# Eleven of 32 columns fetched on TensorE in all seven passes of a graph network

**Profile.** One profiled execution on the slowest core, in us unless ns is written; L12 is line 12 of the kernel. 1 busy time (PEld: TensorE's weight loads), 2 busy tenths in 40 slices (PEclk: granted clock), 3 DMA queues, 4 the chain that ended last, 5 costly groups with the idle time before them and its releaser, 6 DMA issues. The chain is left out here.

```text
span 3334.4 us, 68832 instructions
## 1 busy us (share of the span) xinstructions
PE 2513.2 (75%) x25562; PEld 2236.3 (67%) x25562; DVE 2518.6 (76%) x7627; ACT 1095.4 (33%) x2260; POOL 2339.9 (70%) x2305
## 2 busy tenths in 40 slices
PE   6988559998488888568887588885789882598851
PEld 5867528997258877368776387775388882598741
DVE  5988669997258888668889568887768775778767
ACT  0000020010154554245553355552424432044332
POOL 6777737777547777677776577776377776677773
PEclk9989759999699888789888699897699995699975
DMA  6877713552238888368887288884178772578741
GB/s 214 302 259 253 211 30 96 167 161 70 60 133 291 291 287 278 89 228 286 289 286 234 75 281 293 290 291 154 17 245 258 232 224 57 140 249 250 226 140 28
DMA packets 305726, 664.13 MB, mean 199 GB/s; under 512 B 114185, under 2 KB 123219, under 8 KB 295250
## 3 DMA queue, kind: packets, MB, share of 16 engines
q1 hardware_dynamic: 224158, 572.91, 49.3%
q0 software_dynamic: 73408, 74.25, 11.4%
q10 hardware_dynamic: 7924, 14.13, 1.1%
HBM read 470.86 MB, written 190.21 MB: 198 GB/s over the span
## 5 line engine op out<-in xcount | busy, mean ns | idle before, releaser
L632 POOL DMA_INDIRECT ringG<-tab,src_i x1703 | 1720.4, 1010 | 567.2 <-issue 514.8
L1476 PE MATMUL ps<-big 128*128 128x192 bf16 (+1 forms) x22620 | 2056.8, 251 | 3.9 <-DVE big L930 3.9
L1476 PEld LDWEIGHTS ps<-big 128*128 128x128 bf16 x22620 | 1946.7, 100 | 32.2 <-issue 14.6
L961 DVE SCALAR_TENSOR_TENSOR ringG<-ringG,same 128x64 f32<-128x64 f32 x2075 | 584.3, 282 | 91.0 <-DMA ringG<-tab,src_i 43.0
L1476 PE MATMUL ps<-opener,big 128*128 128x448 bf16 (+1 forms) x455 | 210.8, 490 | 314.1 <-ACT big L716 222.5
L930 DVE TENSOR_SCALAR big<-src_hot_b,node_f 128x1280 bf16<-128x1280 int16 (+1 forms) x633 | 352.2, 579 | 46.5 <-PE ps L1476 30.4
L930 DVE TENSOR_SCALAR big<-big,node_f 128x1280 bf16<-128x1280 int16 (+1 forms) x641 | 354.6, 575 | 41.0 <-PE ps L1476 34.9
L632 POOL DMA_INDIRECT ringG<-in_x,src_i x286 | 301.3, 1054 | 102.0 <-issue 84.8
L961 DVE SCALAR_TENSOR_TENSOR ringQ<-ringQ,same 128x64 f32<-128x64 f32 x1245 | 348.3, 280 | 7.7
L1476 PEld LDWEIGHTS ps<-opener,big 128*128 128x128 bf16 x455 | 55.0, 121 | 414.1 <-ACT big L716 288.8
L1068 DVE SCALAR_TENSOR_TENSOR ringG<-ringG,expo 128x65 f32<-128x65 f32 x830 | 239.1, 288 | 101.3 <-ACT ringG L760 22.7
(11 more groups left out here) (233 smaller groups left out, 1936.8 us busy)
## 6 DMA issues: line engine op xcount, KB each, us to landing
big<-kept SPq DMA_DIRECT2D x195, 960.0 KB
big<-kept SPq DMA_DIRECT2D x65, 1280.0 KB
sums<-ringG SPq DMA_DIRECT2D x260, 256.0 KB, 3.5
ringE<-ef_mix SPq DMA_DIRECT2D x156, 256.0 KB
ringQ<-q_at_start SPq DMA_DIRECT2D x156, 256.0 KB, 4.4
kept<-big SPq DMA_DIRECT2D x39, 960.0 KB, 6.4
sums_w<-ringG SPq DMA_DIRECT2D x104, 264.0 KB, 2.3
ringG<-tab,src_i POOLq DMA_INDIRECT x1703
```

The costliest lines, as they stand in the source:

```text
L632: return pool.indirect_dma_start(out=out_ap, out_offset=None, in_=table, in_offset=bass.IndirectOffsetOnAxis(ap=index, axis=0))
L961: return v.scalar_tensor_tensor(now, before if u == 0 else source[:, (u - 1) * D:u * D], same[:, c:c + 1], now, ALU.mult, ALU.add)
L1476: mm = pe.matmul(ps[:, b, 0:256 + n] if wide else ps[:, b, to:to + n], hot[t][:, u * P:(u + 1) * P], opener[:, 0:256 + n] if wide else spl ...
```

**Timings so far.**

| what | value |
|---|---|
| time, median of 3 runs | 3335.95 us |
| profiled execution: time, span | 3336.22 us, 3334.4 us |
| TensorE products busy | 2513.2 us (75%) |
| TensorE weight loads busy | 2236.3 us (67%) |
| VectorE busy | 2518.6 us (76%) |
| ScalarE busy | 1095.4 us (33%) |
| GpSimd busy | 2339.9 us (70%) |
| mean granted TensorE clock | 0.851 |
| HBM read, written | 470.86 MB, 190.21 MB |

**Reference program.**

```python
agg = jax.ops.segment_sum(x[src], dst, num_segments=N)          # passes 0 and 1
...
for l in range(3):                                              # passes 2, 3 and 4
    cat = jnp.concatenate([h[src], h[dst], edge_features], axis=-1)
    m = jax.nn.relu(cat @ msg_W1[l] + msg_b1[l]) @ msg_W2[l] + msg_b2[l]
    agg = jax.ops.segment_sum(m, dst, num_segments=n_nodes)
    h = _gru_cell(agg, h, ...)
...
e = jax.nn.leaky_relu(alpha_s[src] + alpha_d[dst], 0.2)         # passes 5 and 6
w = jnp.exp(e - segment_max(e, dst)[dst])
out = segment_sum((w / z[dst])[:, None] * h[src], dst)
```

**Patch.**

- All passes fetch (3, 3, 3, 2) = 11 columns on TensorE; before, (3, 2, 3, 2) = 10 in all but pass 1. A one-hot tile of ten columns (128 x 1280) becomes one of 11 (128 x 1408), and six PSUM banks are used instead of five; the edge products, and the counting products in pass 0, have two banks in place of three.
- Pass 0: ScalarE makes 4 of 25 tiles per trip, VectorE 21 (before 25). The 13 stored tiles have 11 columns.
- Pass 1: 13 tiles are loaded, VectorE makes 12 (before 25).
- Message passes: 10 loaded, 6 by ScalarE, 9 by VectorE (before 13, 4 and 8).
- Attention passes: 13 loaded, 12 by VectorE, as before.
- To make room in SBUF, the tiles that don't fit, the eviction buffer and scratch share other buffers. In message passes the loads of the starts wait for the table's split. PE's trip loop in message passes is no longer unrolled by three.

```diff
-KEPT_HOT, GIN_HOT = (3, 2, 3, 2), (3, 3, 3, 2)
-FED, LENT = (4, 3, 3, 3), (1, 1, 1, 1)
-FIRST_FED = 2
-PASSES = ([Pass(0, KEPT_HOT), Pass(1, GIN_HOT)] + [Pass(2 + l, KEPT_HOT, D, FED, LENT) for l in range(NLAYER)]
-          + [Pass(5 + l, KEPT_HOT, WG, FED) for l in range(2)])
+HOT = (3, 3, 3, 2)
+KEPT = (4, 3, 3, 3)
+FIRST_FED = 1
+PASSES = ([Pass(0, HOT, lent=(1, 1, 1, 1)), Pass(1, HOT, fed=KEPT)]
+          + [Pass(2 + l, HOT, fed=(3, 3, 2, 2), lent=(2, 1, 2, 1)) for l in range(NLAYER)]
+          + [Pass(5 + l, HOT, WG, fed=KEPT) for l in range(2)])
...
-EDGE_OPEN, EBANK = 1, 5
+EBANK = 6
...
-            far = beyond.bitcast(BF16)[:, 0:FAR * size].rearrange("p (t e) -> p t e", t=FAR)
+            home = (edge_side[:, UMAX * 3 * D:] if way.k == 0 else nodes[:] if 2 <= way.k < 5 else beyond)
+            far = home[:, 0:FAR * size // 2].bitcast(BF16).rearrange("p (t e) -> p t e", t=FAR)
...
-                sp.dma_start(fed_tiles(q), kept[q][i * P:(i + 1) * P]).then_inc(hot_fed[q], 16)
+                n = way.fed[q]
+                sp.dma_start(first_tiles(q, n), kept[q][i * P:(i + 1) * P, 0:n * way.u * P]).then_inc(hot_fed[q], 16)
...
+            feed_unit(1, 0)
             sp.wait_ge(split_ready, 2)
+            feed_unit(1, 1)
...
                 feed_unit(2 + l, 0)
                 sp.wait_ge(q_scattered, 16 * NT * (l + 1))
+                sp.wait_ge(split_ready, 3 + l)
...
-                    v.tensor_tensor(rows, rows, ps[:, EBANK + g % 3, :], ALU.add).then_inc(edge_added, 1)
+                    v.tensor_tensor(rows, rows, ps[:, EBANK + g % 2, :], ALU.add).then_inc(edge_added, 1)
...
-                    bank = 5 + t % 3
+                    bank = 6 + t % 2
...
-                with pe.Fori(0, (TRIPS - 1) // 3) as r:
-                    for x in range(3):
-                        at = looped(r, 3, x + 1)
-                        for q in range(len(TILES)):
-                            fetch_piece(k, at, q, False)
-                            g = 4 * x + q + 2
-                            edge_products(l, g % ERING, g % 3, r * 48 + 16 * (loads + g // ERING + 1),
-                                          r * 12 + (EDGE_OPEN + l * NG + g - 2))
+                with pe.Fori(1, TRIPS) as i:
+                    for q in range(len(TILES)):
+                        fetch_piece(k, trip_of(i), q, False)
+                        edge_products(l, (q + 2) % ERING, q % 2, i * 16 + 16 * (loads + (q + 2) // ERING),
+                                      i * GROUPS + (l * NG + q + 1 - GROUPS))
```

More of the change, by code:

```diff
@@ L115 @@
 TILES = [range(0, 7), range(7, 13), range(13, 19), range(19, NT)]
-KEPT_HOT, GIN_HOT = (3, 2, 3, 2), (3, 3, 3, 2)
-FED, LENT = (4, 3, 3, 3), (1, 1, 1, 1)
-FIRST_FED = 2
-PASSES = ([Pass(0, KEPT_HOT), Pass(1, GIN_HOT)] + [Pass(2 + l, KEPT_HOT, D, FED, LENT) for l in range(NLAYER)]
-          + [Pass(5 + l, KEPT_HOT, WG, FED) for l in range(2)])
+HOT = (3, 3, 3, 2)
[4 more added lines that the diff above has]
+          + [Pass(5 + l, HOT, WG, fed=KEPT) for l in range(2)])
+LENT_BEFORE = [sum(any(way.lent) for way in PASSES[:k]) for k in range(len(PASSES))]
 HOT_SETS = sorted({way.hot for way in PASSES}, reverse=True)
@@ L198, in build @@
         first_d = dram("first_d", (NP + 1, 1))
-        kept = [dram(f"kept{q}", (TRIPS * P, FED[q] * sum(KEPT_HOT) * P), BF16) for q in range(len(TILES))]
+        kept = [dram(f"kept{q}", (TRIPS * P, KEPT[q] * sum(HOT) * P), BF16) for q in range(len(TILES))]
         ef_mix = dram("ef_mix", (len(COMBOS) * EF, L * P), BF16)
@@ L214, in build @@
         xN = sb("xN", [P, NT, D])
-        yN = sb("yN", [P, NT, W])
-        gN = sb("gN", [P, NT, WG])
+        nodes = sb("nodes", [P, NT * (W + WG)])
+        yN = nodes[:, 0:NT * W].rearrange("p (t d) -> p t d", t=NT)
+        gN = nodes[:, NT * W:].rearrange("p (t d) -> p t d", t=NT)
         ringG = sb("ringG", [P, RING, COLS * WG])
-        ringQ = sb("ringQ", [P, QRING, COLS * D])
-        ringE = sb("ringE", [P, ERING, COLS * P], BF16)
+        edge_side = sb("edge_side", [P, UMAX * 3 * D + FAR * UMAX * P // 2])
+        ringQ = edge_side[:, 0:QRING * COLS * D].rearrange("p (s n) -> p s n", s=QRING)
+        ringE = edge_side[:, QRING * COLS * D:][:, 0:ERING * COLS * P // 2].bitcast(BF16).rearrange(
+            "p (s n) -> p s n", s=ERING)
         src_hot_b = sb("src_hot_b", [P, UMAX * P], I16)
@@ L302, in hot_of, with first_tiles @@
             near = big[:, 0:5 * NP].bitcast(BF16)[:, 0:fit * size].rearrange("p (t e) -> p t e", t=fit)
-            far = beyond.bitcast(BF16)[:, 0:FAR * size].rearrange("p (t e) -> p t e", t=FAR)
+            home = (edge_side[:, UMAX * 3 * D:] if way.k == 0 else nodes[:] if 2 <= way.k < 5 else beyond)
+            far = home[:, 0:FAR * size // 2].bitcast(BF16).rearrange("p (t e) -> p t e", t=FAR)
             return [near[:, t] if t < fit else far[:, t - fit] for t in range(NT)]
-        def fed_tiles(q):
-            size = sum(KEPT_HOT) * P
-            return big[:, 0:5 * NP].bitcast(BF16)[:, TILES[q].start * size:(TILES[q].start + FED[q]) * size]
+        def first_tiles(q, n):
+            size = sum(HOT) * P
+            return big[:, 0:5 * NP].bitcast(BF16)[:, TILES[q].start * size:(TILES[q].start + n) * size]
         def parts_of(way):
             if way.k == 0:
-                home = ringQ[:].rearrange("p s n -> p (s n)")
+                home = edge_side[:]
             elif 2 <= way.k < 5:
@@ L320, in rest_of @@
         def rest_of(way):
-            home = yN[:].rearrange("p t d -> p (t d)") if 2 <= way.k < 5 else ringQ[:].rearrange("p s n -> p (s n)")
+            home = edge_side[:]
             return home[:, 0:NT * way.width].rearrange("p (t d) -> p t d", d=way.width)
-        ef_raw = [ringQ[:].rearrange("p s n -> p (s n)")[:, n * EIGHTH:(n + 1) * EIGHTH] for n in range(2)]
-        ef_parts = ringE[:].rearrange("p s n -> p (s n)")[:, 0:3 * EIGHTH].rearrange("p (k n) -> p k n", k=3)
+        ef_raw = [edge_side[:, n * EIGHTH:(n + 1) * EIGHTH] for n in range(2)]
+        ef_parts = ringE.rearrange("p s n -> p (s n)")[:, 0:3 * EIGHTH].rearrange("p (k n) -> p k n", k=3)
         src_hot = [FM[7][:, 2496:2496 + UMAX * P // 2].bitcast(I16), src_hot_b[:]]
-        zeros = gN[:].rearrange("p t d -> p (t d)")[:, 0:2 * L]
-        dst_i = gN[:].rearrange("p t d -> p (t d)")[:, 2 * L:3 * L - 14].bitcast(I32)
+        zeros = gN.rearrange("p t d -> p (t d)")[:, 0:2 * L]
+        dst_i = gN.rearrange("p t d -> p (t d)")[:, 2 * L:3 * L - 14].bitcast(I32)
         dst_tail = ad_e[:].rearrange("p l o -> p (l o)")[:, 0:14].bitcast(I32)
@@ L516, in keep_piece @@
                 sp.wait_ge(hot_ready, len(TILES) * i + q + 1)
-                sp.dma_start(kept[q][i * P:(i + 1) * P], fed_tiles(q)).then_inc(hot_kept[q], 16)
+                sp.dma_start(kept[q][i * P:(i + 1) * P], first_tiles(q, KEPT[q])).then_inc(hot_kept[q], 16)
             def feed_piece(k, i, q):
@@ L727, in make_lent @@
                 if i == 0:
-                    if q == 0:
+                    if q == 0 and k == 0:
+                        act.wait_ge(split_ready, 1)
+                    elif q == 0:
                         act.wait_ge(bank_done, BANKS_BEFORE[k])
@@ L1009, in message_trip @@
                         start_piece(k, ahead, j)
-                    v.wait_ge(edge_added, EDGE_OPEN + l * NG + g + 1)
+                    v.wait_ge(edge_added, l * NG + g + 1)
                     v.tensor_tensor(rows, rows, q, ALU.add).then_inc(edge_summed, 1)
@@ L1127, in _ @@
             v.memset(zeros, 0.0).then_inc(zero_made, 1)
-            v.sem_inc(edge_added, EDGE_OPEN)
             link(v.memset(zero_row[:], 0.0))
@@ L1332, in _ @@
                 k = 5 + l
-                split_table(k, gN[:])
+                split_table(k, gN)
                 make_unit(k, 0)
@@ L1466, in fetch_piece @@
                 if way.lent[q]:
-                    pe.wait_ge(lent_ready, at(len(TILES), (k - 2) * TRIPS * len(TILES) + q + 1))
+                    pe.wait_ge(lent_ready, at(len(TILES), LENT_BEFORE[k] * TRIPS * len(TILES) + q + 1))
                 for t in TILES[q]:
@@ L1482, in fetch_piece, with trip_of @@
                     mm.then_inc(hot_used, 1)
-            def fixed(i):
+            def trip_of(i):
                 return lambda times, plus: i * times + plus
-            def looped(i, step=1, plus_i=0):
-                return lambda times, plus: i * (times * step) + (times * plus_i + plus)
             def fetch_unit(k, at, first=False):
@@ L1507, in single @@
                 def single(g):
-                    edge_products(l, g % ERING, g % 3, 16 * (loads + g // ERING + 1),
-                                  EDGE_OPEN + l * NG + g - 2 if l * NG + g > 2 else None)
+                    edge_products(l, g % ERING, g % 2, 16 * (loads + g // ERING + 1), l * NG + g - 1 if g >= 2 else None)
                 for g in range(2):
                     single(g)
-                fetch_unit(k, fixed(0), True)
```

(31 more changed lines are left out.)

**Outcome.** New time over old: 0.9853, so faster.

The changed kernel takes 3286.46 us (median of 4 runs, 3284.39 to 3288.82), the kernel before 3334.92 us in the same comparison: a ratio of 0.9853, 95% interval 0.9838 to 0.9868. That is 48.5 us less, where 10 us more was forecast. The profiled execution's span went from 3334.4 to 3285.2 us.

A forecast was written before the change was run, and what follows sets the result against it. GpSimd's gathers were taken to bound the attention passes, a loop through ScalarE's eviction, TensorE and VectorE the message passes. 3336 - 33.5 + 31 + 8 = about 3342 us, shaded up to 3345, range 3303 to 3388.

The forecast's parts named there:

- -33.5 us for the attention passes: Attention passes: one column less per trip takes 13 gathers from each of two passes, 2 x 13 x 1.29 us, all on the path.
- +31 us for the message passes: Message passes: the eleventh column lengthens the loop by 0.8 us net a trip, over 39 trips; saved gathers don't shorten them.
- 0 for the second pass: Second pass: it keeps its 11 columns and its gathers, and loading tiles relieves only VectorE, so 0 us.
- +8 us for the first pass: First pass: TensorE and VectorE pace each other, two PSUM banks replace three, ScalarE takes over four tiles; 8 us longer.
- The strongest way to the other side: TensorE's rate holds through the first piece, message passes cost nothing more, only the attention gain stays: 3303 us; faster 0.33.
- The loop that was named: Message passes: ScalarE's eviction releases TensorE after 4.60 us idle; first piece, VectorE's second addition and four groups lead to the next.
- 1.6 us of added work per trip: Message passes: 0.8 us for seven more products, about 0.5 for a sixth eviction, 0.3 for longer tiles in three groups.
- half of what a steady clock would give back: Message passes: 1.5 us a trip return if TensorE idles less and holds 85 in place of 110 ns a product; half taken.
- where 0.8 was forecast: Message passes, TensorE's first piece: seven more products at 110 ns add 0.8 us to the loop.
- The sixth eviction: Message passes, the loop through ScalarE's eviction: one more eviction adds about 0.5 us, judged by an opener's 0.56 us.
- the delay by ScalarE's six tiles: Message passes: ScalarE's six tiles can delay the eviction; for this the total was shaded up from about 3342 to 3345 us.

**Why the prediction was wrong.**

Forecast were 3345 us, 10 us more, in a range from 3303 to 3388; measured were 3286.46 us, 48.5 us less. Of the forecast's terms the largest, -33.5 us for the attention passes, was right. Three were not: +31 us for the message passes (measured -2.3), 0 for the second pass (-13.0) and +8 us for the first pass (-0.2). The strongest way to the other side that was named, message passes that cost nothing more, at 3303 us, came nearest; of the 16.5 us that are left to it, 13.0 lie in the second pass.

**Attention passes, forecast -33.5 us: right.** The sum was 26 gathers at 1.29 us, and the two passes became 34.3 us shorter. That the number of gathers sets them is shown: with one spare gather per trip put back on GpSimd, and TensorE still fetching 11 columns, they took 381.2 and 379.2 us in place of 364.6 and 363.7 us. This is the main cause of the measured outcome, 34.3 of 48.5 us. It rested on waits that TensorE still had to fill, and few of these are left (from 2480 to 2720 us its products are busy 239.53 of 240 us after the change), so a twelfth column can't be priced in the same way; no run tried one.

**Second pass, forecast 0: wrong, -13.0 us.** The step that failed was that its 21 gathers per trip stay, and loading tiles relieves only VectorE. The count stayed, but each gather became shorter: 1063 ns on average before, 1011 ns after (from 520 to 840 us; over the pass's 273 gathers 1058 and 1015 ns, 12 us). GpSimd was what the pass waited for: between its gathers it waited for almost nothing but its own issue, 70.1 of 71.9 us before and 74.1 of 74.4 us after. VectorE's compares lengthen the gathers. With 13 compares per trip put beside the loaded tiles, gathers took 1056 ns and the pass 372.1 us; with as much VectorE time in sums over one operand, 1009 ns and 361.1 us. The Trainium skill says on its page "SBUF — State Buffer", under "Who interferes with whom", that VectorE and GpSimd share a pair of ports, that `tensor_scalar` can enter modes that hold it when its operands allow, and that `tensor_reduce` never contends on trn2. Both runs agree with that, at 1056 and 1009 ns; that these compares ran in such a mode, no run shows. Before the change the row was there to be read: 29 to 30 gathers per 40 us through most of the second pass, 30 to 32 in the message and attention passes.

**Message passes, forecast +31 us: wrong, -2.3 us.** The loop that was named, from ScalarE's eviction through TensorE's first piece and VectorE's groups back to the eviction, is there, and the eleventh column does cost in it: leaving out 23 of its 25 products per trip made the three passes 32.2 us shorter. The forecast put 1.6 us of added work per trip against 0.75 us, half of what a steady clock would give back because TensorE idles less, and so came to 0.8 us in each of 39 trips. Two steps of this failed.

The first is the size of the added work: 0.7 us were measured, not 1.6. At a granted clock of 1.00 a trip takes 27.4 us with ten columns (the kernel before, with two banks and the loop over one trip) and 28.1 us with eleven. From the first product to the edge products it is 6.75 us with ten and 7.33 us with eleven, 0.58 us where 0.8 was forecast. The sixth eviction, put at 0.5 us, adds nothing on the path: from the start of VectorE's second addition to TensorE's first product it is 1.78 us with five evictions (2089.97 to 2091.75 us) and with six (2104.16 to 2105.94 us). The same two times show nothing of the delay by ScalarE's six tiles for which the forecast was shaded up; with the old split of the tiles the message passes differed by 2.9 us in sum.

The second is where the clock's return comes from. The change to two banks was counted as a loss, and only in the first pass, and the loop that is no longer unrolled was not counted. Both are gains. Put alone into the kernel before, with ten columns, they made the message passes 29.4 us shorter (1208.1 to 1178.7 us in sum); the rest of the change then gives 27.1 us back (to 1205.8 us). That 29.4 us over 39 trips are 0.75 us, just what the forecast took for the clock, is luck. The cause is another one, and the trips gained more: from the third to the twelfth they took 29.3 us on average before and 27.4 us in the last two of these passes. The sum over the passes is less because GpSimd's 286 gathers then set their end.

How two banks gain is read from TensorE's waits. With three banks TensorE ran ahead and then waited once per trip, about 5 us (10 waits, 50.2 us in all, from 1475 to 1775 us), for the eviction; its granted clock was 0.91 on average there, and the first piece behind the wait ran at up to 110 ns a product against 85 ns. With two banks it waits for VectorE ahead of the edge products, in the same stretch at most 1.2 us each time, and 1.4 us ahead of the first product. With two banks and the loop over one trip the clock was 1.00, the first piece ran at 85 ns (61 products in 5.20 us), and VectorE's second addition waited 0.66 us for it, where it had waited 3.09 us. After the whole change, with eleven columns, the clock was 0.98. The price of the clock is shown in the other direction too: 24 products more per trip in the remaining idle time brought it to 1.00, all trips from the third on to 28.0 to 28.5 us, and the three passes down by 17.3 us. That it is not less idle time that keeps the clock up is shown with most of the eleventh column's products left out: with less work and more idle time, cut in pieces, the clock stayed at 0.99.

The loop's part: with two banks but the loop still unrolled by three, the first two message passes had waits of 4.0 to 4.9 us ahead of the first product in third trips, and 110 packets of instructions were fetched; the three passes were 9.1 us shorter than before. With the loop over one trip it was 51 packets, those waits were gone, and the passes were another 20.3 us shorter. The short loop with three banks was not run. The page "Runtime: NRT & Kernel Launch" of the Trainium skill, under "Instruction fetch mechanics", says that a branch whose target is outside the two pages held must fetch it first, and counts this as a reason to unroll; here the packets agree with the first half, and the measured times speak against unrolling a loop whose instructions are then fetched again.

What follows for this kernel, though no run tried it: in the message passes ten columns with two banks and the short loop took 27.1 us less than the eleven that the change uses there.

**First pass, forecast +8 us: wrong, -0.2 us.** TensorE and VectorE pacing each other, two banks in place of three and ScalarE's four tiles were to cost 8 us; the end of the pass did not move. By the traces alone: 13 gathers less would be worth 17 us there, but near the end GpSimd waits for a store to free a slot of the ring, a wait that the kernel before did not have. The waits from 360 to 420 us after the change:

```profile
POOL ringG L642 <- DMA sums<-ringG: 14.8, 1, 14.8
```

The last gather of the pass starts at 407.4 us after and 407.5 us before. No run was made on it, so the cause stays open.

**What to carry to other kernels.**

Ask of every engine not only how many instructions it issues but whether one of them has another length in one stage than in the others; a neighbour's kind of instruction may be the reason, and taking that work off the neighbour pays on the engine that sets the end. Where an engine waits once and long in each round of a loop, look at the rate of its first instructions behind the wait: cutting the wait into short ones, or filling it, can be worth more than the work that a change adds. A resource that is taken away (a bank, an unrolling) is not a cost by itself: price it by the waits it moves. Before a term is added to a loop, check that it lies on the loop's path: the sixth eviction was a term of 0.5 us in the sum and nothing on the path.

**What was not expected of the hardware.**

- VectorE compares of 128 x 1408 int16 into bf16, 0.58 us each, at 25 per trip, lengthen an indirect gather from 1.01 to 1.06 us on average; sums over 430 float32 values of one operand, of the same length, do nothing to it (1009 ns).
- TensorE's granted clock stayed at 0.99 with waits ahead of the edge products adding up to 24.9 us in 300 us, none over 1.1 us, and 15.9 us ahead of the first products, none over 1.4 us. It was 0.91 with one wait of about 5 us per trip. After the change it still fell in 13 of 30 trips, behind waits of at most 1.45 us that look the same in the trips where it did not fall; what decides there is open.
- A loop of TensorE unrolled by three trips (about 850 products, 750 of them fetching) had waits of 4.0 to 4.9 us with no releaser but issue, in two of three passes with the same code; in the third, in which fewer instruction packets were fetched (10 against 27 and 36), it had none.
